# Placing the matmul operands of a split-precision attention kernel at multiples of 512 bytes in SBUF

## What was changed

All operand tiles of the products are declared first, behind a filler tile `ahead` of 384 bytes a partition. The rows of `wv_h` and `wv_l` are lengthened from 258 to 384 elements (1,032 to 1,536 bytes), of which the products read the same 258. Shapes, instructions and waits are otherwise as before.

```diff
-    VN = D + 2
+    VN, VS = D + 2, D + P
@@
+        ahead = sb("ahead", [P, 96])
+        w_h = sb("w_h", [P, DT, D], F32R)
+        w_l = sb("w_l", [P, DT, D], F32R)
+        h_h = sb("h_h", [P, DT, D], F32R)
+        h_l = sb("h_l", [P, DT, D], F32R)
+        wv_h = sb("wv_h", [P, DT, VS], F32R)
+        wv_l = sb("wv_l", [P, DT, VS], F32R)
+        x_h = sb("x_h", [P, 2, DT, S], F32R)
+        x_l = sb("x_l", [P, 2, DT, S], F32R)
+        x1_h = sb("x1_h", [P, 2, DT, S], F32R)
+        x1_l = sb("x1_l", [P, 2, DT, S], F32R)
+        t_h = sb("t_h", [P, 2, DT, S], F32R)
+        t_l = sb("t_l", [P, 2, DT, S], F32R)
+        v_h = sb("v_h", [P, NV, ST, D], F32R)
+        v_l = sb("v_l", [P, NV, ST, D], F32R)
+        a_h = sb("a_h", [P, 2, ST, S], F32R)
+        a_l = sb("a_l", [P, 2, ST, S], F32R)
 
         we_in = sb("we_in", [P, DT, D])
...
-        w_h = sb("w_h", [P, DT, D], F32R)
...
-        wv_h = sb("wv_h", [P, DT, VN], F32R)
-        wv_l = sb("wv_l", [P, DT, VN], F32R)
...
-        x_h = sb("x_h", [P, 2, DT, S], F32R)
...
-        a_l = sb("a_l", [P, 2, ST, S], F32R)
...
-                                         [(x1_h[:, n, c, c0], wv_h[:, c, :]) for c in range(DT)]
-                                         + [(x1_h[:, n, c, c0], wv_l[:, c, :]) for c in range(DT)]
-                                         + [(x1_l[:, n, c, c0], wv_h[:, c, :]) for c in range(DT)])
+                                         [(x1_h[:, n, c, c0], wv_h[:, c, 0:VN]) for c in range(DT)]
+                                         + [(x1_h[:, n, c, c0], wv_l[:, c, 0:VN]) for c in range(DT)]
+                                         + [(x1_l[:, n, c, c0], wv_h[:, c, 0:VN]) for c in range(DT)])
```

More of the change, by code:

```diff
@@ L58, in build @@
         warm = sb("warm", [P, 2])
-        w_h = sb("w_h", [P, DT, D], F32R)
-        w_l = sb("w_l", [P, DT, D], F32R)
-        h_h = sb("h_h", [P, DT, D], F32R)
-        h_l = sb("h_l", [P, DT, D], F32R)
-        wv_h = sb("wv_h", [P, DT, VN], F32R)
-        wv_l = sb("wv_l", [P, DT, VN], F32R)
         uT = sb("uT", [P, DT, B])
@@ L103, in build @@
         a_nat = sb("a_nat", [P, 2, ST, S])
-        a_h = sb("a_h", [P, 2, ST, S], F32R)
-        a_l = sb("a_l", [P, 2, ST, S], F32R)
         o_sb = sb("o_sb", [P, NO, DT, S])
```

## What the kernel has to compute

```python
u  = gelu(cond @ W_proj + b_proj)
x1 = x + (u @ W_u)[:, None, :] + x @ W_e
X  = concat([broadcast(cond), x1], axis=-1)
A1 = (cond @ Wq1 + bq1) . (cond @ Wk1 + bk1) / 16        # the same for all keys
A2 = (x1 @ Wq2 + bq2) @ (x1 @ Wk2 + bk2).T / 16
A  = softmax(A2) - alpha * softmax(A1)
out = x1 + A @ (X @ Wv + bv)
```

## Where the time went without the edit

| what | before |
|---|---|
| median of 3 runs | 252.11 us (251.99 to 253.74) |
| the profiled execution's own time / its span | 253.48 us / 251.6 us |
| TensorE busy (PE) | 247.0 us, 98%, x2004 |
| weight loads (PEld) | 244.5 us, 97% |
| VectorE, ScalarE, GpSimd busy | 162.3 us, 155.3 us, 122.1 us |
| granted TensorE clock, mean | 1.000 |
| chain that ended last | PE 95%, DVE 3%, ACT 1% |

### Its profile

One profiled execution on the slowest core, in us unless ns is written; L12 is line 12 of the kernel. 1 busy time (PEld: TensorE's weight loads), 2 busy tenths in 40 slices (PEclk: granted clock), 3 DMA queues, 4 the chain that ended last, 5 costly groups with the idle time before them and its releaser, 6 DMA issues.

```text
span 251.6 us, 5498 instructions
## 1 busy us (share of the span) xinstructions
PE 247.0 (98%) x2004; PEld 244.5 (97%) x2004; DVE 162.3 (65%) x382; ACT 155.3 (62%) x399; POOL 122.1 (49%) x104
## 2 busy tenths in 40 slices
PE   8999999999999999999999999999999999999995
PEld 7999999999999999999999999999999999999994
DVE  1238676666677665666777666666776667667664
ACT  3432677766666677666666677666666776666673
POOL 4724425556665443566665444466654444562220
PEclk9999999999999999999999999999999999999999
DMA  6900145535354544545553554352545555433304
GB/s 231 348 14 0 48 123 168 167 92 165 126 168 150 163 148 132 161 113 154 166 164 134 158 168 167 131 162 90 171 132 165 162 167 152 142 128 106 104 22 147
DMA packets 32714, 35.26 MB, mean 140 GB/s; under 512 B 4016, under 2 KB 19632, under 8 KB 32688
## 3 DMA queue, kind: packets, MB, share of 16 engines
q1 hardware_dynamic: 32256, 34.75, 44.2%
q10 hardware_dynamic: 432, 0.17, 0.2%
HBM read 18.65 MB, written 16.25 MB: 139 GB/s over the span
## 4 chain that ended last, share of the span: by engine, by line
PE 95%; DVE 3%; ACT 1%; issue 0%; DVEq 0%; ACTq 0%
PE o_ps L274 36%; PE v_ps L274 18%; PE t_ps L274 17%; PE s_ps L274 17%; PE v_ps L355 2%; PE o_ps L268 1%; PE v_ps L394 1%; PE s_ps L268 1%; DVE v_l L578 0%; ACT a_cut L499 0%; ACT e_nat L489 0%; DVE t_l L572 0%; DVE x_l L565 0%; DVE a_blocks L585 0%; PE v_ps L350 0%
## 5 line engine op out<-in xcount | busy, mean ns | idle before, releaser
L242 POOL TENSOR_TENSOR a_l<-a_keys,a_h 128x512 fp32r<-128x512 f32 x30 | 38.9, 1298 | 102.1 <-ACT a_h L484 102.1
L489 ACT ACTIVATE e_nat<-s_ps,exp_bias 128x256 f32<-128x256 f32 x64 | 29.8, 471 | 67.4 <-DVE exp_bias L599 67.4
L250 POOL TENSOR_TENSOR x_h<-x_col,zeros 128x512 fp32r<-128x512 f32 x32 | 41.5, 1296 | 15.7 <-PE o_ps L274 11.6
L585 DVE STREAM_TRANSPOSE a_blocks<-a_cut 128x512 f32<-128x512 f32 x30 | 21.4, 712 | 34.9 <-ACT a_cut L499 34.9
L252 POOL TENSOR_TENSOR x_l<-x_col,x_h 128x512 fp32r<-128x512 f32 x32 | 41.5, 1295 | 2.5
L565 DVE SCALAR_TENSOR_TENSOR x_l<-o_ps,rT,x_h 128x256 fp32r<-128x256 f32 x64 | 28.0, 479 | 17.1 <-ACT x_h L469 17.1
L499 ACT ACTIVATE a_cut<-e_nat,neg_alpha_p,r_den 128x256 f32<-128x256 f32 x60 | 32.8, 594 | 7.1 <-DVE r_den L603 7.1
L469 ACT ACTIVATE x_h<-o_ps,rT 128x256 fp32r<-128x256 f32 x64 | 27.0, 474 | 7.0 <-PE o_ps L274 4.5
L572 DVE SCALAR_TENSOR_TENSOR t_l<-t_ps,h0T,t_h 128x256 fp32r<-128x256 f32 x64 | 28.0, 479 | 1.2 <-ACT t_h L475 0.9
L475 ACT ACTIVATE t_h<-t_ps,h0T 128x256 fp32r<-128x256 f32 x64 | 26.2, 458 | 2.3 <-DVE h0T L633 2.3
L274 PE MATMUL o_ps<-x_l,w_h 128*128 128x256 f32 x128 | 26.2, 286 | 0.0
(11 more groups left out here) (101 smaller groups left out, 529.5 us busy)
## 6 DMA issues: line engine op xcount, KB each, us to landing
x_col<-in_x_columns SPq DMA_DIRECT2D x32, 256.0 KB, 3.2
out<-o_sb SPq DMA_DIRECT2D x31, 256.0 KB, 3.2
a_dram<-a_blocks SPq DMA_DIRECT2D x30, 256.0 KB, 2.1
a_keys<-a_dram SPq DMA_DIRECT2D x120, 64.0 KB, 2.0
wv_in<-in_wv_rows SPq DMA_DIRECT2D x2, 256.0 KB, 5.6
wk2T_in<-in_wk_columns SPq DMA_DIRECT2D x1, 257.0 KB, 4.3
wp_in<-in_wp_rows SPq DMA_DIRECT2D x1, 256.0 KB, 2.9
we_in<-in_we_rows SPq DMA_DIRECT2D x1, 256.0 KB, 3.8
```

The costliest lines, as they stand in the source:

```text
L242: nc.gpsimd.tensor_tensor(a_l[:, i % 2].rearrange("p k (s b j) -> p (k s) b j", s=ST, b=QB), keys_of(i), a_h[:, i % 2].bitcast(F32).rearra ...
L250: nc.gpsimd.tensor_tensor(x_h[:, j % 2], x_col[:, j % NX], zeros[:], ALU.add).then_inc(xh_done, 1)
L489: last = activation(e_nat[:, s, :], s_ps[:, s, :], ACT.Exp, bias=exp_bias[:, s:s + 1], accum_out=den[:, s:s + 1])
```

## Expected

The prediction took TensorE to bound the kernel, with only the distance between matmuls able to change. It took half of a 2.5 us saving: 252.1 - 1.2 = 250.9 us, range 246.8 to 252.9.

## Measured

The kernel now needs 0.69% more time.

The changed kernel is slower by 0.7%: 254.61 us as the median of 7 runs (253.88 to 255.20) against 252.76 us of 7 runs before (251.99 to 253.74), ratio 1.0069 with a 95% interval of 1.0050 to 1.0088. In the comparisons further down the kernel before was timed again beside the others; one slow execution of it there, of 476.96 us, is left out.

What follows compares the result with a forecast made beforehand.

Steps and rivals of the forecast that it cites:

- TensorE bounds the kernel: Middle of the run: TensorE busy for all of 100 us, 842 matmuls of 118.8 ns; only the distance between matmuls can change.
- the differences between the products before: Five products of a sequence: 1.41 to 1.45 us for 12 matmuls, perhaps from operands' place, order of weights or traffic.
- at the mix's pace all round: All five products at the mix's 1.41 us for 12 matmuls, values at 1.42: about 2.5 us saved in 32 sequences.
- The term of -0.08 us a sequence: Saving per sequence if all products ran at the mix's pace: 0.01 + 0.03 + 0.02 + 0.02 = 0.08 us.
- the 1.2 us taken off: Half of the 2.5 us saving over 32 sequences, subtracted from 252.1 us.
- The prediction's way to the other side: Operands at the same place in 512 bytes: TensorE's reads meet other engines' writes, 1.5 ns more a matmul, 2.9 us, 255.0 us.
- a tail worth 2.5 ns a matmul: A misplacement cost shared by all products before; 2.5 ns off each matmul would give 247.3 us.

## Review

### Why the prediction was wrong

The main cause of the measured outcome: the change put the weights and the moving columns of every product at the same distance from a multiple of 512 bytes, and in this kernel such pairs of 256 columns settle at 120.0 ns a matmul, slower than most pairs that lie apart. Of the five products of a sequence, four had lain apart, and two of these ran at 117.8 ns: the mix (attention times values) and the queries. These two lost 27 and 26 ns in their 12 matmuls each, all five products together 67 ns a sequence, 1.9 us in the 28 sequences of the steady loop. With the old distances restored inside the new order of the tiles the loop returned to 7140 ns a sequence and the kernel to 252.90 us against 252.82; with all operands moved 32 bytes further but still alike it stayed at 7207 ns; with the two operands of each product 64 bytes apart it took 247.86 us.

- That TensorE bounds the kernel, that nothing but the distance between two matmuls could change, and that such a change lies wholly on the path to the end, held: 842 matmuls in 100 us became 835, both at the full clock and without a gap.
- The prediction read the differences between the products before (1.41 to 1.45 us for 12 matmuls) as possibly due to the operands' places, the order of weights or traffic. The places were right in part: the restored distances brought each product back within 1 ns. The order may have its share, as two products with the same places, 32 and 192, took 118.9 and 117.8 ns a matmul; no run isolated it. Traffic isn't needed for them: TensorE alone showed a spread of 113.5 to 121.3 ns, and the pair at 0 and 0 took 120.0 ns both alone and in the changed kernel with all engines at work. The Trainium skill, page "SBUF — State Buffer", section "Who interferes with whom", says that TensorE's ports are shared with no other engine. The runs agree so far, by those two 120.0 ns.
- The step that failed is the gain that was added up by setting every product to the pace of the fastest, "at the mix's pace all round": it took the mix (1.41 us for 12 matmuls) as what a good place gives, and supposed that the change would bring the rest to it. The mix was fast with its weights (192) and its columns (352) apart; the change brought the mix and the queries to the pace of the scores, the one product whose operands lay alike before (1.44 us for 12). The term of -0.08 us a sequence was +0.067, and the 1.2 us taken off was 1.9 us added (252.76 to 254.61). A hint of the sign stood in the kernel before: `t` and `x1`, the operands of the scores, lay a multiple of 512 apart, and the last six matmuls of the scores ran at 120.0 ns, more than the mix's and the queries' 117.8.
- The prediction's way to the other side, that the same place in the 512 bytes costs 1.5 ns a matmul, came near in size (1.1 ns). No row stood behind the 1.5 ns, so its nearness is luck, and part of its mechanism was wrong: it named the other engines' writes as what TensorE's reads would meet. What counts is how its own two reads, weights and columns, lie to each other. This case, at 255.0 us, had been left outside the range of 246.8 to 252.9, and the measured 254.61 lies outside it as well.
- That a cost might fall on all products alike was named as a tail worth 2.5 ns a matmul. A cost on most of them exists, and is larger, but sits in how the two operands lie to each other, so alignment could not remove it: 64 bytes apart, the undelayed scores, mix and queries took 1360 ns for 12, 113.3 each.

How the two reads meet is not settled. The Trainium skill, page "SBUF — State Buffer", section "Who interferes with whom", calls TensorE's two read ports, one for the columns and one for the weights, independent. The measurement differs as far as the pace goes: shifting one of the operands by 64 bytes with nothing else running moved the pace from 120.0 to 113.5 ns, whichever of the two was shifted, and shifting both brought it back to 119.8. Whether the ports themselves or something behind them is shared, no run shows.

With 64 as with 128 columns a matmul still took 111.7 ns once settled, so at few columns the columns don't set the pace; that it is the weight load is likely but was not isolated. By the same skill's page "TensorE: Matmul & The Clock Gate", section "LDWEIGHTS (loading the stationary operand)", 128 weight columns take 128 / 1.2 = 106.7 ns as an estimate, and the trace is 5 ns above it. 512 columns took 226.7 ns, and there was no trial of places at that size.

### What to carry to other kernels

Where TensorE is busy throughout and each matmul of some 256 fp32r columns has its own weights, place the two operands of a product relative to each other, not to a round address: measure the pace of a few dozen matmuls for some distances, and take one that is fast (64 bytes apart here, 5% faster than alike while nothing delays TensorE). Read paces from the starts in the timeline, stage by stage, and before generalising from the fastest stage look at what sets it apart. After such a gain look for the next limit at once: here ScalarE and VectorE took over with a period of 6.92 us, which gave back 3.1 us of the 9.4 that undelayed sequences would have brought.

### What the runs showed of the hardware

- The pace of back-to-back pairs of weight load and matmul depends on both start addresses, by up to 7% (113.5 to 121.3 ns). While nothing delays TensorE it repeats: the same 7140 or 7207 ns came back sequence after sequence, and in kernels whose absolute addresses differ.
- Small distances matter: with the weights at 0, moving columns at 0, 16, 64 and 128 bytes took 120.0, 116.8, 113.5 and 118.5 ns. Weights at 0 and at 256 gave the same pace within about 0.2 ns at every place of the columns.
- The single distances between matmuls aren't even but settle into a pattern: exactly 120 ns each, or 114 and 119 in turn, or 124 and 116 in turn. This takes some matmuls. In the changed kernel the first seven matmuls of the rows of x1, which follow the values with their 258 columns, still ran at 116.7 to 120.8 ns, and only then at 120.
- The same operands at the same places can run in either of two patterns: with weights and columns 64 bytes apart, the 12 matmuls of the queries took 1360 to 1366 ns in 18 of 28 sequences and 1413 to 1416 in the other ten. The slower ones came only where the second half of the mix ahead of them had left its even pattern, though not each time; no run tested what makes the difference.
- With a new 128x128 weight block for each matmul, 64 and 128 columns took the same 111.7 ns, 256 columns 120.0 and 512 columns 226.7, the last two with both operands at multiples of 256 bytes.
